# A graph network kernel on one core: longest lists first, spread padding rows, moved gathers and loads, and a shorter gate computation

**Profiler page.** The page is one execution under the profiler, slowest core; times in us unless marked ns, Lnnn a source line. Parts: engine busy times, 40 slices in busy tenths (PEclk is TensorE's granted clock), DMA queues, the critical chain, the costliest instruction groups (busy, mean ns, idle before and its releaser), DMA issues. The chain is left out here.

```text
span 2889.1 us, 25473 instructions
## 1 busy us (share of the span) xinstructions
PE 1703.7 (59%) x6320; PEld 1271.6 (44%) x6320; DVE 1360.2 (47%) x3364; ACT 1013.8 (35%) x2393; POOL 1789.4 (62%) x1830
## 2 busy tenths in 40 slices
PE   0400178887777632168777687788888788760007
PEld 0100155554444421146544476666766677660006
DVE  8998626666997696122200113332333333322166
ACT  7600044443333311035453224433444344331006
POOL 1001637777777777777777477777777777767300
PEclk9999989998555655599976698998999898885559
DMA  4003243333334773233333213222212212214728
GB/s 104 0 7 106 81 151 101 102 102 116 97 100 119 220 235 68 83 117 101 99 106 106 76 27 41 41 40 40 40 31 35 40 40 41 40 40 11 72 80 307
DMA packets 104562, 242.96 MB, mean 84 GB/s; under 512 B 34483, under 2 KB 54045, under 8 KB 101410
## 3 DMA queue, kind: packets, MB, share of 16 engines
q0 software_dynamic: 73104, 135.55, 23.2%
q1 hardware_dynamic: 30370, 100.08, 9.8%
q10 hardware_dynamic: 1008, 6.42, 0.6%
HBM read 177.01 MB, written 61.78 MB: 83 GB/s over the span
## 5 line engine op out<-in xcount | busy, mean ns | idle before, releaser
L1414 POOL DMA_INDIRECT a_rows<-tab_gat,a_stage x780 | 743.9, 954 | 246.5 <-issue 236.4
L1208 POOL DMA_INDIRECT row_buf<-tab_gnn,tile_lists x557 | 560.2, 1006 | 211.8 <-issue 189.6
L1386 PE MATMUL sum_ps<-row_buf,Dr 128*128 128x256 f32 x1114 | 426.1, 517 | 343.7 <-DMA row_buf<-tab_gnn,tile_lists 342.9
L1600 PE MATMUL yp<-room 128*128 128x256 f32 x1568 | 412.7, 426 | 175.8 <-ACT room L1623 175.8
L1386 PEld LDWEIGHTS sum_ps<-row_buf,Dr 128*128 128x128 f32 x1114 | 250.2, 248 | 490.3 <-DMA row_buf<-tab_gnn,tile_lists 271.5
L1245 ACT ACTIVATE Dr<-cst,tile_lists 128x128 f32<-128x128 f32 x833 | 254.4, 387 | 550.6 <-PE sum_ps L1386 545.8
L1600 PEld LDWEIGHTS yp<-room 128*128 128x128 f32 x1568 | 334.9, 217 | 248.1 <-ACT room L1623 174.9
L1590 PE MATMUL hid<-XT,room 128*128 (+2 forms) x1600 | 352.6, 376 | 8.7 <-PEq L1053 8.7
L1208 POOL DMA_INDIRECT room<-tab_gnn,tile_lists x276 | 275.4, 998 | 84.1 <-issue 73.7
L1590 PEld LDWEIGHTS hid<-XT,room 128*128 128x128 f32 x1600 | 300.6, 191 | 49.0 <-issue 8.8
L1440 DVE TENSOR_TENSOR a_e<-a_rows,kept 128x20 f32<-128x20 f32 x156 | 29.7, 191 | 559.2 <-DMA a_rows<-tab_gat,a_stage 546.4
(11 more groups left out here) (312 smaller groups left out, 2198.7 us busy)
## 6 DMA issues: line engine op xcount, KB each, us to landing
y_rest<-y_sb SPq DMA_DIRECT2D x24, 1024.0 KB, 3.9
XT<-y_rest SPq DMA_DIRECT2D x34, 512.0 KB, 12.2
src_rowsa<-room SPq DMA_DIRECT2D x32, 512.0 KB
a_rows<-tab_gat,a_stage POOLq DMA_INDIRECT x780
row_buf<-tab_gnn,tile_lists POOLq DMA_INDIRECT x557, 2.8
room<-y_rest SPq DMA_DIRECT2D x14, 512.0 KB, 15.1
tab_gnn<-hb ACTq DMA_DIRECT2D x7, 896.0 KB, 3.6
X<-in_x SPq DMA_DIRECT2D x7, 784.0 KB, 19.3
```

What stands on the lines that cost most here:

```text
L1208: pool.indirect_dma_start(rows[t % ROWS], None, tab_gnn, row_index(idx_i, t)).then_inc(landed[t % ROWS // 2], 16)
L1386: pe.matmul(ps[w % 3], Dr[:, t % (2 * BATCH_D), :], rows[t % ROWS], start=(j == 0), stop=(j == TPW - 1)).then_inc(summed, 1)
L1414: pool.indirect_dma_start(rows[:, q, r, :], None, tab_gat, row_index(stage[:, q, :], r)).then_inc(landed[q], 16)
L1600: mm = pe.matmul(yp[e_][:, v, :], hh[:, e_, k, v * P:(v + 1) * P], w2_sb[:, e_, k, :], start=(k == 0), stop=(k == FT - 1))
```

**Old kernel.**

| what | us |
|---|---|
| median of 3 runs (2886.68 to 2888.3) | 2887.6 |
| the profiled execution's own time | 2891.32 |
| its span | 2889.1 |
| POOL busy | 1789.4 (62%) |
| PE busy | 1703.7 (59%) |
| DVE busy | 1360.2 (47%) |
| ACT busy | 1013.8 (35%) |

**Reference program.**

```python
xn = layernorm(x)
x = x + gnn(xn, src, dst) + mix(xn)   # 100000 edges; linear attention
x_flat = layernorm(x)                 # GAT and experts work on this
h = (x_flat @ W_gat).reshape(M, 4, 4)            # 4 heads, 4 experts
e = leaky_relu(a_src[src] + a_dst[dst], 0.2)     # 131072 edges and one loop per node
alpha = softmax of e over the edges that enter a node
scores = layernorm(segment_sum(h[src] * alpha)).mean over heads
topk_s, topk_i = top_k(scores, 2);  w = softmax(topk_s)
out = x + sum over experts of gate[e] * (gelu(x_flat @ W1[e] + b1[e]) @ W2[e] + b2[e])
```

**Modification.** Six things are changed.

1. `order_vector` sorts descending: the key is 64 x (131072 - degree) + place. The empty slot stays last.
2. The table gets 128 padding rows instead of one, and partition p pads with row `ZERO_ROW + p`, from a new column of the constants. `prod`, a temporary of the table's computation, moves from `raw` to the room of `xn`.
3. Of the 49 source gathers, 27 stay at tile 504; the last 22 (`LATE`) are issued behind the last tile. `indices_vector` moves from the GNN block to the start of DVE's list in the GAT block. ACT waits for it (`idx_ready`) before it stages, and SP before it loads b2, which shares `raw`. `room_free` no longer waits for it.
4. `gat_vec` is loaded at the start of the GAT block.
5. DVE moves the last window's y after iteration 34 (of 38 or 39) instead of after the last, and computes the one-hot `hot` there. SP then stores y_last and loads the first 19 windows without waiting for them in the block; DVE and ACT wait before they read y, after the gates. `least` is 35 instead of 34.
6. The gates: the best two scores and the numbers of their experts are found with max, is_equal and min. Two numbers per node are put back into window order instead of four: the code 4a + b of the two experts, and the Exp of the difference of the two scores. The four gates are decoded from them afterwards.

```diff
-    tab_gat = nc.dram_tensor("tab_gat", [PADDED + 1, GATW], F32).ap()
+    tab_gat = nc.dram_tensor("tab_gat", [PADDED + P, GATW], F32).ap()
@@ order_vector
-        link(dve.scalar_tensor_tensor(ks[0][:, 0:W], deg[:, :], 64.0, iota[:, 0:W], ALU.mult, ALU.add))
+        link(dve.tensor_scalar(ks[1][:, 0:W], deg[:, :], -64.0, 64.0 * SORTED, ALU.mult, ALU.add))
+        link(dve.tensor_tensor(ks[0][:, 0:W], ks[1][:, 0:W], iota[:, 0:W], ALU.add))
...
-        link(dve.tensor_scalar(t["left"][:, :], b[:, 0:W], 1.0 / 64, None, ALU.mult))
+        link(dve.tensor_scalar(t["left"][:, :], b[:, 0:W], -1.0 / 64, float(SORTED), ALU.mult, ALU.add))
@@ indices_vector
-        link(dve.scalar_tensor_tensor(raw[:, :, :], raw[:, :, :], -float(ZERO_ROW), by_slot, ALU.add, ALU.mult))
-        link(dve.tensor_scalar(by_slot, raw[:, :, :], float(ZERO_ROW), None, ALU.add),
-             dve.memset(t["idx"][:, 0:ROUNDS, W:SLOTS], float(ZERO_ROW)), dve.memset(t["idx"][:, ROUNDS, :], float(ZERO_ROW)))
+        link(dve.scalar_tensor_tensor(raw[:, :, :], raw[:, :, :], zero_row, by_slot, ALU.subtract, ALU.mult))
+        link(dve.tensor_scalar(by_slot, raw[:, :, :], zero_row, None, ALU.add),
+             dve.tensor_scalar(t["idx"][:, 0:ROUNDS, W:SLOTS], iota[:, 0:ROUNDS].unsqueeze(2), 0.0, zero_row, ALU.mult, ALU.add),
+             dve.tensor_scalar(t["idx"][:, ROUNDS, :], iota[:, 0:SLOTS], 0.0, zero_row, ALU.mult, ALU.add))
@@ GNN block, DVE and POOL
-                plan_vector(dve, link, ta, GAT_RING, LOOPS * TURNS + 1)
-                indices_vector(dve, link, ta)
+                plan_vector(dve, link, ta, GAT_RING, LOOPS * TURNS + 2)
                 dve.sem_inc(room_free, 1)
...
-                        sources_gpsimd(pool, ta)
+                        pool.wait_ge(ta["lists_stored"], 16 * (ROUNDS + 2))
+                        pool.wait_ge(ta["src_known"], 1)
+                        sources_gpsimd(pool, ta, range(W - LATE))
...
+                sources_gpsimd(pool, ta, range(W - LATE, W))
@@ GAT block, SP
+                for c in range(3):
+                    sp.dma_start(vec[:, c, :], gat_vec[c:c + 1, :].to_broadcast([P, 16])).then_inc(v_in, 16)
                 sp.dma_start(b1_sb[:, :, :], b1.rearrange("p (e k) -> p e k", e=EXPERTS)).then_inc(b_in, 16)
+                sp.wait_ge(idx_ready, 1)
...
-                sp.wait_ge(y_out, 16 * (PAIRS + 1))
+                sp.wait_ge(y_out, 16 * PAIRS)
                 for w in range(PREFETCH):
                     load_y(sp, w, y_in)
-                sp.wait_ge(y_in, 16 * PREFETCH)
-
+                sp.wait_ge(y_out, 16 * (PAIRS + 1))
@@ GAT block, ACT and DVE
                 n = iterations(act, ta, GAT_RING)
+                act.wait_ge(idx_ready, 1)
                 stage_first(act)
...
+                link = link_on(dve, own_step)
+                indices_vector(dve, link, ta)
+                dve.sem_inc(idx_ready, 1)
                 attend_free(dve)
...
-                with dve.Fori(LOOPS * TURNS, n) as it:
-                    for h in range(2):
-                        attend_half(dve, it, h)
+                for h in range(2):
+                    attend_half(dve, LOOPS * TURNS, h)
                 dve.wait_ge(y_out, 16 * PAIRS)
                 for u in range(UNITS - EXPERTS, UNITS):
                     move(u, u % EXPERTS, 1)
+                link(dve.tensor_tensor(hot, iota[:, 0:W].unsqueeze(2).to_broadcast([P, W, W]),
+                                       ta["kw"][:, 0:W].unsqueeze(1).to_broadcast([P, W, W]), ALU.is_equal))
+                with dve.Fori(LOOPS * TURNS + 1, n) as it:
+                    for h in range(2):
+                        attend_half(dve, it, h)
@@ gates, DVE
-                for e_ in range(EXPERTS):
-                    for f in range(e_):
-                        link(dve.tensor_tensor(less[:, :], sco[:, :, f], sco[:, :, e_], ALU.is_ge))
-                        link(dve.tensor_tensor(rank[:, :, e_], rank[:, :, e_], less[:, :], ALU.add))
-                        link(dve.tensor_tensor(less[:, :], sco[:, :, f], sco[:, :, e_], ALU.is_lt))
-                        link(dve.tensor_tensor(rank[:, :, f], rank[:, :, f], less[:, :], ALU.add))
...
+                for k in range(TOP):
+                    link(dve.tensor_reduce(best[:, k, :], sco[:, :, :], AX.X, ALU.max))
+                    link(dve.tensor_tensor(is_top[:, :, :], sco[:, :, :], each(best[:, k, :]), ALU.is_equal))
+                    link(dve.tensor_tensor(is_top[:, :, :], is_top[:, :, :], expert_less, ALU.mult))
+                    link(dve.tensor_reduce(found[:, k, :], is_top[:, :, :], AX.X, ALU.min))
+                    if k == 0:
+                        link(dve.tensor_tensor(is_top[:, :, :], expert_less, each(found[:, 0, :]), ALU.is_equal))
+                        link(dve.scalar_tensor_tensor(sco[:, :, :], is_top[:, :, :], -3e38, sco[:, :, :], ALU.mult, ALU.add))
+                link(dve.scalar_tensor_tensor(code[:, 1, :], found[:, 0, :], float(EXPERTS), found[:, 1, :], ALU.mult, ALU.add))
+                link(dve.tensor_tensor(found[:, 0, :], best[:, 1, :], best[:, 0, :], ALU.subtract))
                 dve.sem_inc(a_in, 1)
-                for e_ in range(EXPERTS):
-                    link(dve.tensor_tensor(picked, hot, ex[:, :, e_].unsqueeze(1).to_broadcast([P, W, W]), ALU.mult))
-                    link(dve.tensor_reduce(gates[:, :, e_], picked, AX.X, ALU.add))
+                for k in (1, 0):
+                    if k == 0:
+                        dve.wait_ge(a_out, 2)
+                    link(dve.tensor_tensor(picked, hot, code[:, k, :].unsqueeze(1).to_broadcast([P, W, W]), ALU.mult))
+                    link(dve.tensor_reduce(turned_[:, k, :], picked, AX.X, ALU.add))
...
                 dve.sem_inc(gates_ok, 1)
+                dve.wait_ge(y_in, 16 * PREFETCH)
```

More of the change, by code:

```diff
@@ L482, in most_gpsimd, with sources_gpsimd @@
         pool.partition_all_reduce(most[:, 0:W], t["left"][:, :], P, REDUCE_MAX).then_inc(t["most_ready"], 1)
-    def sources_gpsimd(pool, t, first_pass=True):
-        if first_pass:
-            pool.wait_ge(t["lists_stored"], 16 * (ROUNDS + 2))
-        pool.wait_ge(t["src_known"], 1)
-        for w in range(W):
+    def sources_gpsimd(pool, t, slots):
+        for w in slots:
             pool.indirect_dma_start(raw[:, w, :], None, t["src_rows"], row_index(prow_i, w)).then_inc(t["src_got"], 16)
@@ L530, in _ @@
                         most_gpsimd(pool, t)
-                        sources_gpsimd(pool, t, False)
+                        pool.wait_ge(t["src_known"], 1)
+                        sources_gpsimd(pool, t, range(W))
                     @block.sync
@@ L1547, in build @@
         PREFETCH = len(y_buf)
+        gate_tmp = accf[:, in_acc * Y:]
+        hot, picked = (gate_tmp[:, i * W * W:(i + 1) * W * W].rearrange("p (a b) -> p a b", b=W) for i in range(2))
         UNITS, LAG, PER_LOOP = (PAIRS + 1) * EXPERTS, 2, 2 * EXPERTS
@@ L1693, in build @@
         mean, vr, rt = (sb(n, [P, W]) for n in ("g_mean", "g_var", "g_root"))
-        sco, rank, ex, gates = (sb(n, [P, W, EXPERTS]) for n in ("sco", "rank", "ex", "gates"))
-        less = sb("less", [P, W])
-        gate_tmp = accf[:, in_acc * Y:]
-        hot, picked = (gate_tmp[:, i * W * W:(i + 1) * W * W].rearrange("p (a b) -> p a b", b=W) for i in range(2))
-        v_in, step, a_in, a_out, gates_ok, even_done, odd_done, scaled, added, stored = sems(
-            "gat_vec_loaded", "gate_step", "gate_act_in", "gate_act_out", "gates_ready", "even_windows_done",
+        sco, is_top, gates = (sb(n, [P, W, EXPERTS]) for n in ("sco", "is_top", "gates"))
+        best, found = sb("best", [P, 2, W]), sb("found", [P, 2, W])
+        code, code_i, turned_ = sb("code", [P, 2, W]), sb("code_i", [P, 2, W], I32), sb("turned_back", [P, 2, W])
+        step, a_in, a_out, gates_ok, even_done, odd_done, scaled, added, stored = sems(
+            "gate_step", "gate_act_in", "gate_act_out", "gates_ready", "even_windows_done",
             "odd_windows_done", "y_scaled", "odd_added", "stored")
@@ L1719, in _ @@
             def _(sp):
-                for c in range(3):
-                    sp.dma_start(vec[:, c, :], gat_vec[c:c + 1, :].to_broadcast([P, 16])).then_inc(v_in, 16)
                 outs = 0
@@ L1745, in _ @@
                 act.wait_ge(a_in, 2)
-                act.activation(ex[:, :, :], sco[:, :, :], ACT.Exp).then_inc(a_out, 1)
+                act.activation(code[:, 0, :], found[:, 0, :], ACT.Exp).then_inc(a_out, 1)
                 act.wait_ge(gates_ok, 1)
+                act.wait_ge(y_in, 16 * PREFETCH)
                 def take(k):
@@ new lines, in _ @@
+                link(dve.tensor_scalar(code_i[:, 0, :], turned_[:, 1, :], float(EXPERTS * EXPERTS + EXPERTS), None, ALU.add),
+                     dve.tensor_scalar(best[:, 0, :], turned_[:, 0, :], 1.0, None, ALU.add))
+                link(dve.tensor_scalar(code_i[:, 1, :], code_i[:, 0, :], EXPERTS - 1, None, ALU.bitwise_and),
```

(9 more changed lines are left out.)

48 lines of the change are left out of this document (26 added, 22 removed).

**After the run.** The kernel now needs 4.3% less time.

The kernel after took 2763.5 us (median of 4 runs, 2762.2 to 2764.5), the kernel before 2887.1 on the same chip: ratio 0.9573, 95% interval 0.9562 to 0.9585. The forecast was 2766. The profiled execution took 2763.0 us, span 2761.2, against 2889.1: 127.9 us less, where the sum of the forecast said 122.1. The same untouched code differs between executions too: the last GNN gather ends between 1591.5 and 1594.4 us in eight kernels that leave that stage as it is in the kernel after.

A forecast was written before the change was run, and what follows sets the result against it. POOL's count of gathers was taken to bound the kernel from 1139 to 2707.5 us, then a chain of waits to the end. Gains summed to 122.1: 2891.3 - 122.1 = 2769.2, less 3.7 gives 2766 us; range 2755 to 2788.

The forecast's parts named there:

- Late gathers: GNN stage: 22 source gathers moved behind the last GNN gather take 27.5 us off POOL's path, 1 lost, 26.5 us gained.
- the cover: POOL's idle stretch of 28.5 us between its last GNN gather and the next block's first, claimed 1 us longer than the gathers.
- rival 2: Change of blocks: moved gathers not hidden, DVE's table instructions hold POOL or the barrier waits; 5 to 27 us, typically 2774; chance 0.09.
- `indices_vector`: net 0: Moved beside the own-row gathers: two stretched gathers cost 4.8 us there as before, net 0, bounds -2 to +2.
- Longest first and padding: GAT loop: one turn less, 25.0 us; 128 padding rows, 14.3 at the loop's end and 2.8 from POOL's 3.13 us wait.
- Rival 3: GAT loop: padding units stay slow whatever row they read; gain shrinks by 8, POOL stalls some 6 us more; 2780 us; chance 0.08.
- rival 4: GAT loop: distinct padding rows cost the DMA engines more than one shared row; 2927 us at 12 us a unit; chance 0.02.
- The one-hot in the loop: GAT loop: this two-input DVE instruction stretches one gather from 0.94 to 3.35 us, 2.4 us lost, bounds 0 and 2.7.
- The prefetch beside gathers: GAT loop: y's 19 loads run beside gathers, lag about 6.2 us within the ring's 10; 0 lost, at most 18.
- Rival 1: GAT loop: y's prefetch starves the gathers, 18 us of POOL idle, 2784 us; chance 0.08.
- End of the loop to den: From DVE's last GAT instruction to den: of 38.4 us about 1.2 stay, 37.2 gained, bounds 36 and 38.
- Gates: From den to the first scaled y, 54.9 us before: 18.7 gained, 14.3 of it from two un-permutes fewer; bounds 16 and 21.

**Why the prediction was right, and where its terms were off.**

**Late gathers: 26.5 forecast.** 22 gathers left the GNN stage as told, and it became 35.5 us shorter where 32.3 were in the sum. The GNN and source gathers are 877.0 us busy instead of 884.0, where 4.8 less was forecast for `indices_vector`. The rest is no more than executions differ by: with the padding rows alone, which leave this stage as it was, the same groups are 881.4 us busy and the stage ends 2.4 us earlier than in the trace of before. The step that failed is the cover: "that cover is 1 us longer than the gathers" took the whole idle stretch of the earlier trace rows as free. POOL's next block begins no sooner than 4.2 us behind its last gather, so the cover was 24.4 us and 19 gathers would have filled it. Lost were 3.1 us where 1 was forecast: the mechanism of rival 2 ("the barrier waits"), below the lower end of its price. The sign of being wrong that the prediction named for this, a gap of POOL above 5 us, did not show: its gap was 4.15, but it had forecast 1 to 3.

**`indices_vector`: net 0.** Right in kind: two stretched gathers, 3.7 us in the new place for 4.8 forecast. ACT and DVE were covered: ACT still idles 8.7 us before its Exp (14.3 before) and DVE 9.8 for the own rows (15.4 before).

**Longest first and padding.** 150 units, 760 gathers and 25 us for a turn, as measured by the order undone (27). The last gather's lag fell by 14.4 us for 14.3, and the padding rows alone gave 15.9 for 17.1. POOL's wait in the loop fell from 10.1 to 5.4; that of the last Gelus stayed (5.4 for 6.38). The 2.8 us forecast from the wait of 3.13 show with the rows alone: there POOL, 2.4 us behind the kernel before until then through busier gathers, draws level in the last 20 gathers, where that wait was. Rival 3 is refuted by the DMA share, 0.14 in the padded rounds, and rival 4 by the same rows. Rival 3's price was too low for what one shared row does in this order: 8 + 6 us said, some 20 measured.

**The one-hot in the loop: -2.4.** One gather took 2.63 us for 0.94, 1.7 lost: the term was taken from a stretch of 3.35, beside an instruction of the same length. The rule of the Trainium skill weighed in the prediction ("SBUF — State Buffer", "Who interferes with whom") would have made it 0 (the time 2.4 us lower, that is, and the sum of gains 2.4 higher); the rows at 1624.98, 1627.87 and 2559.19 stand against it for POOL's gathers.

**The prefetch beside gathers: 0, at most 18.** With y after the loop, units 136 to 140 lag 2.8, 1.7, 1.6, 1.5 and 1.7 us; after, beside the prefetch, 6.8, 5.5, 5.1, 4.4 and 4.6. So the loads do hold the gathers' landing by 3 to 4 us, and the ring of row buffers covers it: POOL doesn't wait. That is the lag which the earlier trace rows suggested, and it agrees in sign with the Trainium skill, "DMA: Bandwidth & Descriptors", "Queues, rings and completion order". Rival 1 had the mechanism and not the price.

**End of the loop to den: 37.2 forecast, 34.6 measured.** The step that failed is what stays, "leaving the block and the register loads, about 1.2 us": 3.8 stay. DVE spends 2.9 us of issue behind the block's end, and they go with the second pass that is jumped over. Before, DVE waited for y much longer, so the trace of before couldn't show it.

**Gates: 18.7 forecast, 22.3 measured.** The two un-permutes were taken at their old price of 7.13 us each; they take 5.38. Both products lost 1.75 us with the stride, 3.5 in all, nearly all of the 3.6 missing. The search for the two best took 4.4 us for 4.4, the decoding 3.2 for 3.3.

That the total came within 3 us is partly luck, as the errors partly cancel: 3.2 more gained in the GNN stage, 1.1 in the own rows, 1.2 in the loop, 0.1 behind it, 3.6 in the gates and 1.3 in the final sum, against 2.1 less at the change of blocks and 2.6 before den. That is 5.8 in all, the difference of 127.9 and 122.1.

**What to carry over.**

A gather whose padding all reads one row of DRAM keeps the DMA engines far busier than one of random rows: spread the padding over some rows, above all where the padded gathers come in a stretch. An engine's idle stretch ahead of a block's end is not all free for more DMA issues, and an engine that issues a row of large loads is held by the issuing itself. Ask when each engine reaches the block's end. A wait that hides a smaller one (y's loads over the jump, here) also hides it from the profile: keep some us for what appears when the large one goes.

**What was not expected of the hardware.**

- One shared padding row: DMA share 0.73 against 0.14 with 128 rows; units 8.1 us apart at the slow pace (8.1 also in the earlier trace rows) and 9.8 beside a store of y, where POOL issues one in 6.25. Eight rows: 0.17.
- 19 loads of 512 KB hold SP for 14 us of issuing (6.71 for 12 and 7.24 for 7).
- With 22 or 25 gathers issued last in a block, POOL's next block began 4.2 to 4.4 us behind the last of them, and not sooner.
- A jump over a large skipped body costs DVE 2.9 us before the next block's first instruction, beside three packets on an instruction queue; 5.46 us where large loads fill the DMA engines.
- An fp32 operand with a stride of 16 bytes makes a product of 2401 elements 4.42 us for 2.67.
